# Result rows laid out by expert order within a token, with an early load and sum of the lower half

**Profiler page.** One profiled execution on the slowest core, in us unless ns is written; L12 is line 12 of the kernel. 1 busy time (PEld: TensorE's weight loads), 2 busy tenths in 40 slices (PEclk: granted clock), 3 DMA queues, 4 the chain that ended last, 5 costly groups with the idle time before them and its releaser, 6 DMA issues.

```text
span 155.6 us, 2652 instructions
## 1 busy us (share of the span) xinstructions
PE 108.7 (70%) x751; PEld 88.9 (57%) x751; DVE 81.3 (52%) x331; ACT 55.5 (36%) x145; POOL 87.6 (56%) x122
## 2 busy tenths in 40 slices
PE   6897999999999987167959999999788900000000
PEld 2277898989989886143427898869558800000000
DVE  0489799668786676647002675455453440000760
ACT  3162578686874664151005323551350500000000
POOL 4572541667686777857700477777777777730000
PEclk9999999999999999855899999999999996555555
DMA  1689971131313312133154254662543111108995
GB/s 42 207 226 392 317 255 52 41 127 38 104 54 109 119 37 104 52 104 126 52 140 136 67 144 121 190 190 56 186 112 116 36 44 51 48 30 196 228 250 137
DMA packets 16834, 19.60 MB, mean 126 GB/s; under 512 B 2352, under 2 KB 12362, under 8 KB 16822
## 3 DMA queue, kind: packets, MB, share of 16 engines
q1 hardware_dynamic: 14518, 15.19, 33.8%
q0 software_dynamic: 2304, 4.27, 8.4%
HBM read 9.27 MB, written 10.70 MB: 128 GB/s over the span
## 4 chain that ended last, share of the span: by engine, by line
POOL 27%; issue 27%; DMA 17%; DVE 12%; PE 8%; SPq 3%; POOLq 2%; ACT 1%; DVEq 0%
POOL slots L427 14%; POOL chosen L496 9%; DMA chosen<-result,dst 8%; DMA picked<-chosen 4%; SPq L347 2%; DMA xs<-slots 2%; DMA x_all<-in_L_attn_x_dram 2%; DVE result L858 1%; DVE biased L854 1%; DMA slots<-rows,slot_i 1%; PE outp L1053 1%; PE gu L1042 1%; POOL rstd L375 1%; PE outp L922 1%; POOL rstd L415 1%
## 5 line engine op out<-in xcount | busy, mean ns | idle before, releaser
L496 POOL DMA_INDIRECT chosen<-result,dst x40 | 38.9, 972 | 21.8 <-DVE result L858 12.0
L427 POOL DMA_INDIRECT slots<-rows,slot_i x32 | 31.7, 990 | 15.1 <-issue 12.4
L605 ACT ACTIVATE hidden<-gu,b1T 128x256 f32<-128x256 f32 (+1 forms) x32 | 16.5, 527 | 36.0 <-PE gu L1042 34.9
L1053 PE MATMUL outp<-we_sb,hidden 128*128 128x128 f32 x160 | 19.5, 276 | 0.0
L1053 PEld LDWEIGHTS outp<-we_sb,hidden 128*128 128x128 f32 x160 | 18.8, 192 | 0.6
L1042 PE MATMUL gu<-xsT,we_sb 128*128 128x256 f32 (+1 forms) x64 | 18.6, 434 | 0.0
L912 PE MATMUL gu<-xnT_high,w_high 128*128 128x256 f32 x56 | 17.4, 310 | 0.0
L922 PE MATMUL outp<-w_sb,prod 128*128 128x128 f32 x128 | 16.1, 279 | 0.0
L840 DVE COPY xsT<-turned 128x256 f32<-128x256 f32 (+1 forms) x16 | 7.2, 485 | 16.9 <-PE turned L1034 16.9
L913 PE MATMUL gu<-xnT_rest,w_high 128*128 128x256 f32 x56 | 15.8, 282 | 0.0
L914 PE MATMUL gu<-xnT_high,w_rest 128*128 128x256 f32 x56 | 15.8, 282 | 0.0
(11 more groups left out here) (129 smaller groups left out, 176.5 us busy)
## 6 DMA issues: line engine op xcount, KB each, us to landing
slots<-blank SPq DMA_DIRECT2D x1, 2640.0 KB, 9.6
xs<-slots SPq DMA_DIRECT2D x7, 330.0 KB, 3.0
rows_kept<-rows SPq DMA_DIRECT2D x8, 264.0 KB, 2.1
we_sb<-in_L_ffn_w_dram SPq DMA_DIRECT2D x16, 128.0 KB, 2.9
picked<-chosen SPq DMA_DIRECT2D x4, 256.0 KB, 4.4
w_sb<-in_L_attn_w_dram SPq DMA_DIRECT2D x3, 256.0 KB, 3.2
x_all<-in_L_attn_x_dram SPq DMA_DIRECT2D x4, 160.0 KB, 3.5
chosen<-result,dst POOLq DMA_INDIRECT x40
```

The source lines that it names most:

```text
L427: pool.indirect_dma_start(slots, bass.IndirectOffsetOnAxis(ap=slot_i[:, c, n:n + 1], axis=0), rows[:, c % NR, m, k, :], None, bounds_check ...
L496: pool.indirect_dma_start(chosen, bass.IndirectOffsetOnAxis(ap=dst[:, q, j:j + 1], axis=0), result[:, q, j, :], None, bounds_check=T * TOP ...
L605: act.activation(hidden[:, f, lo:hi], hid_ps[:, 2 * n + f, 0:hi - lo], ACT.Gelu, bias=b1T[:, bass.ds(NEF * e + f, 1)]).then_inc(hid_ready, 1)
L1053: mm = pe.matmul(eo_ps[:, n, j - lo, :], hidden[:, f, j * P:(j + 1) * P], we2_sb[:, q, f, :], start=(f == 0), stop=(f == NEF - 1))
```

**Starting point.**

| | us |
|---|---|
| median of 3 runs | 157.53 |
| the profiled execution, its own time | 157.24 |
| its span, first to last instruction | 155.6 |
| first of the 40 result scatters starts | 87.25 |
| last of them starts | 137.02 |
| first load of `chosen` is issued | 139.26 |
| last VectorE instruction starts | 151.48 |

**Computes.**

```python
x = x + _L0_attn_ref(_layernorm(x), w0, w1, w2)      # 8 chunks of 64 positions, decay carried on
# _L0_ffn_ref, on z = _layernorm(x):
logits = xf @ router_w + router_b
topk_p, topk_i = jax.lax.top_k(softmax(logits), 2)
topk_p = topk_p / topk_p.sum(-1)
cap = 640                                             # ceil(1.25 * 2048 * 2 / 8)
h = gelu(buf @ w1[e] + b1[e])                         # per expert, up to 640 rows
eo = h @ w2[e] + b2[e]
out = x + sum over the token's two experts of eo[row] * weight
```

**Modification.**

`chosen` becomes two halves: row token (lower) for the result of whichever of a token's two experts has the smaller number, row T + token (upper) for the other. To know which, VectorE writes the sum of the two expert numbers into a spare column of the row (`BOTH`) in the first stage; at expert e a row is upper where that sum is less than 2e (`upper`, `twice_id`). All lower rows have landed once experts 0 to 6 have. Token rows lie at the end as 16 consecutive tokens per partition, so x1 is stored to DRAM by chunk (`x1_rows`) and loaded back in that form (`x1_own`). SP and ScalarE each issue half of the pieces of the loads and stores, all over 128 partitions.

```diff
@@ -31,7 +31,7 @@
 EPS = 1e-5
 TOP = 2
 ROW = P + 4
-DEST, GATE = P, P + 1
+DEST, GATE, BOTH = P, P + 1, P + 2
 SPLIT = 3
 NOWHERE = 1.0e6
 
@@ -56,11 +56,13 @@
     HALVES = ((0, 2 * P), (2 * P, CAP))
     DOWN = ((0, 2), (2, NJ))
 
-    PIECES = [(0, 0, NC // 2), (0, NC // 2, NC), (1, 0, NC // 2 + 1), (1, NC // 2 + 1, NC)]
+    NT = T // P
+    PIECES = ((0, 5), (5, 10), (10, 13), (13, NT))
 
     slots = nc.dram_tensor("slots", [E * T, ROW], F32).ap()
     rows_kept = nc.dram_tensor("rows_kept", [NC, P, NM * TOP * ROW], F32).ap()
-    chosen = nc.dram_tensor("chosen", [T * TOP, P], F32).ap()
+    chosen = nc.dram_tensor("chosen", [TOP * T, P], F32).ap()
+    x1_rows = nc.dram_tensor("x1_rows", [B, S, D], F32).ap()
 
     with ExitStack() as ctx:
         def sb(name, shape, dt=F32):
@@ -84,6 +86,7 @@
         expert_base = sb("expert_base", [P, NM, E])
         nowhere = sb("nowhere", [P, NC * NM, E])
         dest_id = sb("dest_id", [P, NC, NM, TOP])
+        twice_id = sb("twice_id", [P, E])
         base_row = sb("base_row", [1, NM, E], BF16)
         minus_half = sb("minus_half", [P, NC * NM])
         blank = sb("blank", [P, NJ, ROW])
@@ -163,9 +166,11 @@
         biased = sb("biased", [P, NJ, P])
         result = sb("result", [P, 2, NJ, P])
 
-        picked = sb("picked", [P, NM, NC, TOP * P])
-        summed = sb("summed", [P, NM, NC, P])
-        final = sb("final", [P, NM, NC, P])
+        upper = sb("upper", [P, 2, NJ])
+        x1_own = sb("x1_own", [P, NT, P])
+        picked = sb("picked", [P, TOP, NT, P])
+        based_on = sb("based_on", [P, NT, P])
+        final = sb("final", [P, NT, P])
 
 
         gu = ps("gu", [P, 2, NF, CT])
@@ -227,8 +232,11 @@
         hid_in_psum, hid_ready, eo_in_psum = sem("hid_in_psum"), sem("hid_ready"), sem("eo_in_psum")
         biased_ready, result_ready = sem("biased_ready"), sem("result_ready")
         result_sent = [sem(f"result_sent{q}") for q in range(2)]
-        picked_loaded = [sem(f"picked_loaded{m}") for m in range(len(PIECES))]
-        summed_ready, final_ready, out_stored = sem("summed_ready"), sem("final_ready"), sem("out_stored")
+        both_ready, upper_ready = sem("both_ready"), sem("upper_ready")
+        x1_stored, x1_loaded = sem("x1_stored"), sem("x1_loaded")
+        lower_loaded = [sem(f"lower_loaded{m}") for m in range(len(PIECES))]
+        upper_loaded = [sem(f"upper_loaded{m}") for m in range(len(PIECES))]
+        based_ready, final_ready, out_stored = sem("based_ready"), sem("final_ready"), sem("out_stored")
 
         def by_expert(step):
 
@@ -267,6 +275,30 @@
 
             eng.sem_inc(settled[who], 1)
 
+        by_order = chosen.rearrange("(k p i) d -> k p i d", k=TOP, i=NT)
+        out_own = out.rearrange("b s d -> (b s) d").rearrange("(p i) d -> p i d", i=NT)
+
+        def take_lower(eng, n):
+
+            if n < 2:
+                eng.wait_ge(result_sent[0], 16 * NJ * (E // 2))
+                eng.wait_ge(result_sent[1], 16 * NJ * (E // 2 - 1))
+            lo, hi = PIECES[n]
+            eng.dma_start(picked[:, 0, lo:hi, :], by_order[0][:, lo:hi, :]).then_inc(lower_loaded[n], 16)
+
+        def take_upper(eng, n):
+
+            if n < 2:
+                eng.wait_ge(result_sent[1], 16 * NJ * (E // 2))
+            lo, hi = PIECES[n]
+            eng.dma_start(picked[:, 1, lo:hi, :], by_order[1][:, lo:hi, :]).then_inc(upper_loaded[n], 16)
+
+        def store_out(eng, n):
+
+            lo, hi = PIECES[n]
+            eng.wait_ge(final_ready, n + 1)
+            eng.dma_start(out_own[:, lo:hi, :], final[:, lo:hi, :]).then_inc(out_stored, 16)
+
         block = ctx.enter_context(nc.Block())
 
 
@@ -314,8 +346,13 @@
             for c in range(NC):
                 sp.wait_ge(rows_ready, 2 * c + 2)
                 sp.wait_ge(meta_ready, 2 * c + 2)
+                sp.wait_ge(both_ready, c + 1)
                 sp.dma_start(rows_kept[c], rows[:, c % NR].rearrange("p m k r -> p (m k r)"))\
                     .then_inc(rows_stored[c % NR], 16)
+                sp.wait_ge(x1_ready, c + 1)
+                for h in range(2):
+                    sp.dma_start(x1_rows[h::2, c * CHUNK:(c + 1) * CHUNK, :].rearrange("m s d -> s m d"),
+                                 x1_all[h * CHUNK:(h + 1) * CHUNK, c, :, :]).then_inc(x1_stored, 16)
 
 
             sp.wait_ge(dispatched, 1)
@@ -335,23 +372,21 @@
                 if not isinstance(e, int):
                     sp.wait_ge(eo_in_psum, 2 * e - 2)
                     load_expert(e, q)
+                elif e == 1:
+                    sp.wait_ge(x1_stored, 32 * NC)
+                    sp.dma_start(x1_own[:, :, :], x1_rows.rearrange("b s d -> (b s) d").rearrange("(p i) d -> p i d", i=NT))\
+                        .then_inc(x1_loaded, 16)
 
             by_expert(load_slots)(sp, E)
 
 
-            for q in range(2):
-                sp.wait_ge(result_sent[q], 16 * NJ * (E // 2))
-            by_token = chosen.rearrange("(b c s k) d -> b s c (k d)", b=B, c=NC, k=TOP)
-            for n, (m, lo, hi) in enumerate(PIECES):
-                for h in range(2):
-                    sp.dma_start(picked[h * CHUNK:(h + 1) * CHUNK, m, lo:hi, :], by_token[2 * m + h][:, lo:hi, :])\
-                        .then_inc(picked_loaded[n], 16)
-            for n, (m, lo, hi) in enumerate(PIECES):
-                sp.wait_ge(final_ready, n + 1)
-                for h in range(2):
-                    sp.dma_start(token_rows(out, 2 * m + h)[:, lo:hi, :],
-                                 final[h * CHUNK:(h + 1) * CHUNK, m, lo:hi, :]).then_inc(out_stored, 16)
-            sp.wait_ge(out_stored, 32 * len(PIECES))
+            take_lower(sp, 0)
+            take_lower(sp, 2)
+            take_upper(sp, 0)
+            take_upper(sp, 2)
+            store_out(sp, 0)
+            store_out(sp, 2)
+            sp.wait_ge(out_stored, 16 * len(PIECES))
 
 
         @block.gpsimd
@@ -398,10 +433,10 @@
             stepped(pool.iota(ints[:, 0:NM * E], pattern=[[0, NM], [T, E]], base=0, channel_multiplier=0))
             stepped(pool.tensor_copy(expert_base[:, :, :].rearrange("p m e -> p (m e)"), ints[:, 0:NM * E]))
             stepped(pool.tensor_copy(base_row[:, :, :], expert_base[0:1, :, :]))
+            stepped(pool.tensor_tensor(twice_id[:, :], expert_id[:, 0, :], expert_id[:, 0, :], ALU.add))
             for h in range(2):
                 stepped(pool.iota(ints[h * CHUNK:(h + 1) * CHUNK, :],
-                                  pattern=[[TOP * CHUNK, NC], [TOP * 2 * S, NM], [1, TOP]],
-                                  base=TOP * h * S, channel_multiplier=TOP))
+                                  pattern=[[CHUNK, NC], [2 * S, NM], [0, TOP]], base=h * S, channel_multiplier=1))
             pool.tensor_copy(dest_id[:, :, :, :].rearrange("p c m k -> p (c m k)"), ints[:, :])\
                 .then_inc(const_ready, 1)
             rstd_of(1)
@@ -420,6 +455,7 @@
                     pool.wait_ge(slots_blank, 16)
                 pool.wait_ge(rows_ready, 2 * c + 2)
                 pool.wait_ge(meta_ready, 2 * c + 2)
+                pool.wait_ge(both_ready, c + 1)
                 pool.wait_ge(slot_ready, c + 1)
                 for m in tiles:
                     for k in range(TOP):
@@ -607,6 +643,13 @@
 
             by_expert(experts)(act, E)
 
+            take_lower(act, 1)
+            take_lower(act, 3)
+            take_upper(act, 1)
+            take_upper(act, 3)
+            store_out(act, 1)
+            store_out(act, 3)
+
 
         @block.vector
         def _(dve):
@@ -679,6 +722,12 @@
                 dve.tensor_tensor(pick_all[:, c], expert_id[:, :, :].rearrange("p (m k) e -> p m k e", k=TOP),
                                   best_id[:, :, 0:TOP].rearrange("p m (k o) -> p m k o", o=1)
                                   .to_broadcast([P, NM, TOP, E]), ALU.is_equal).then_inc(pick_ready, 1)
+                if c >= NR:
+                    dve.wait_ge(rows_sent[c % NR], 16 * NM * TOP * (c // NR))
+                    dve.wait_ge(rows_stored[c % NR], 16 * (c // NR))
+                dve.tensor_tensor(rows[:, c % NR, :, :, BOTH],
+                                  best_id[:, :, 0:1].to_broadcast([P, NM, TOP]),
+                                  best_id[:, :, 1:2].to_broadcast([P, NM, TOP]), ALU.add).then_inc(both_ready, 1)
                 dve.wait_ge(pick_ready, c + 1)
                 dve.tensor_tensor(mask_all[:, c], pick_all[:, c, :, 0, :], pick_all[:, c, :, 1, :], ALU.add)\
                     .then_inc(mask_ready, 1)
@@ -846,8 +895,11 @@
                 dve.wait_ge(xs_loaded[q], 16 * pairs + 16)
                 if pairs_before(e):
                     dve.wait_ge(result_sent[q], 16 * NJ * pairs)
-                dve.tensor_copy(dst[:, q, :], xs[:, q, :, DEST]).then_inc(xs_read, 1)
+                dve.tensor_scalar(upper[:, q, :], xs[:, q, :, BOTH], twice_id[:, bass.ds(e, 1)], float(T),
+                                  ALU.is_lt, ALU.mult).then_inc(upper_ready, 1)
```

(17 more changed lines are left out.)

**Estimate beforehand.** POOL's 40 result scatters set the pace, then a 16.3 us tail bound by transfers. Terms: 148.45 + 0.2 + 0.25 + 0.35 = 149.25 span against 155.6, -6.35 us, so 157.53 - 6.35 = 151.2 us, range 149.8 to 153.8.

**After the run.** Change in run time: -3.8%.

The changed kernel takes 151.7 us at the median of four runs (151.19 to 152.41), the kernel before 157.5 us. The ratio is 0.9616, with a 95% interval of 0.9566 to 0.9667: faster by 3.8%. The forecast was 151.2 us in a range of 149.8 to 153.8, faster with 0.91. The profiled execution has a span of 150.2 us and a time of 152.14; the sum of the prediction had 149.25 for the span.

What follows compares the result with a forecast made beforehand.

Steps and rivals of the forecast that it cites:

- twice_id: Front: one more small POOL instruction among its constants, ahead of the reciprocal root; 0 to 0.26 us, 0.25 taken.
- The sum of expert numbers: First stage: VectorE's new write between pick and mask, on the path in seven chunks; 0, 0.6 or 1.5 us, 0.35 taken.
- x1 out: First stage: sixteen 64 KB stores of x1 on SP, covered by SP's waits and little-busy DMA engines; 0.
- x1 back: Near 80 us: 1.05 MB load ahead of expert 2's rows, 2.8 us, hidden by a 2.85 us reserve; 0.
- Destinations: Two more small instructions per expert, about 0.3 us, covered by POOL's list of scatters; 0.
- Last landing: End of the scatters: their packets share DMA engines with the lower loads; 0 to 1.5 us, 0.2 taken.
- Upper half: Tail: loads issued at 139.26, first two pieces landed at 143.15, four additions in 2.85 us, done at 146.0.
- Store: End: 0.1 wait, 0.35 issue, 2.0 landing and end after the last addition; 2.45 us, the stores' bytes in by then.
- old rate: Rival for the tail: transfers stay at 226 GB/s, a gain of only 3.7 us, 153.8 us; chance 0.12.
- rival of the late lower half: Lower loads let go only with the upper ones, all eight additions after 139.26; 153.8 us; chance 0.03.
- slower rival's stretch: First stage: VectorE's new write waits for an unlanded scatter or copy, 1.4 us per chunk; 160.6 us; chance 0.03.
- hold of POOL: Rival: VectorE's early sums hold POOL's last scatter, last landing 0.8 to 1.7 us later, 152.0 to 152.9; chance 0.05.

Runs made afterwards that it cites:

- one-queue kernel: Against the change: SP alone issues all loads and stores of the end, x1_own loaded behind SP's last expert load; 152.45 us, ratio 0.9602.
- two with cut transfers: The change with each end load and store cut in two: 64-partition halves, 155.12 us (0.9854); even and odd tokens, 512-byte runs, 153.22 us (0.9720).
- second profile: The change itself, unaltered, run and profiled again on the same chip as two later kernels; 152.38 us, ratio 0.965.

**Why the prediction was right, and where its terms were off.**

The bound and the mechanism were read rightly: a tail of transfers, half of whose input can be fetched under POOL's 40 scatters, and the cadence of these untouched. The time is 0.5 us from the forecast, but that is in part luck. The span is 0.95 us above its sum, and below the misses are 1.91 us in one direction and 0.96 in the other. The profiled execution's time is 1.24 above the 150.9 forecast for it; 0.3 of that lies outside the span, since the time stands 1.94 to 2.01 above it in the four runs of the change and 1.64 before. The one-queue kernel and the two with cut transfers have 1.58 to 1.69, so it goes with the form of the end; why is open. Term by term, against the first profile of the change:

- *twice_id*: 0.25 forecast, 0.18 in this profile: the reciprocal root starts at 9.99, before at 9.80, and the last dispatch scatter 0.18 later. In the second profile of the same kernel the root starts at 9.73, so a steady cost is not shown.
- *The sum of expert numbers*: 0.35 forecast, 0 measured. In one of the chunks the pick starts at 45.61 and the mask at 45.83, 0.22 apart as in the earlier trace rows, with the new write between them at 45.71, and `prod` 0.09 behind. The lower bound was the true value.
- *x1 out*: 0 forecast. The dispatch phase keeps its pace of about 6.56 us per chunk (its reciprocal roots start at 31.06, 37.62, 44.17, 50.74, 57.31, before at 30.84, 37.41, 43.97, 50.53, 57.10).
- *x1 back*: 0 forecast, 0.86 in this profile and 0 in six of eight. The step looked at expert 2, behind the load, and not at expert 0 and 1, whose transfers it runs beside. The miss is the missing bound, not the likely value, and the cause of the 0.86 is not shown. The load itself was mis-sized: it landed 7.0 us after its issue, not 2.8, and the reserve covered that too.
- *Destinations*: 0 forecast, but a scatter of 1.10 us. The later `result` comes to lie on a scatter's start: 0.12. Ten of the twelve profiles with the new instructions have one or two scatters held by a `result`, by 0.08 to 0.31 us; the one before has none.
- *Last landing*: 0.2 forecast for contention, 0.01 measured. In the second profile 0.59, from the hold.
- *Upper half*: 3.89 forecast from issue to the first `final`, 3.94 measured. The four additions 2.85 forecast, 2.50 measured, since they overlap by some 0.1 each where the old ones waited in between.
- *Store*: 2.45 forecast from the last addition to the end, 3.33 measured. This is the term that failed. The working took the landing of a lone last store and said that the bytes would be in by then. They are not: 1.05 MB start to move at 146 and fill the DMA engines to 148.9 at 350 GB/s, and the landing comes on top. The tail is still a tail of transfers, and the end had to be summed over the bytes from the first store on.

Together: -0.07 - 0.35 + 0.86 + 0.12 - 0.19 + 0.05 - 0.35 + 0.88 = +0.95, the whole difference of the spans.

The rivals. The old rate did not stay, but the reason given, nearness of rows, hid two causes, of which run length has the smaller part. The rival of the late lower half was priced at 2.6 us above the forecast and cost 3.6 when built: behind it the upper loads share the engines and the stores start later. The slower rival's stretch did not show; its place costs nothing. On the hold of POOL the prediction's evidence was read wrongly. The earlier trace rows shows that none of the 40 scatters was long, and I took it as proof that two SBUF inputs do no harm. It shows only that no scatter started inside such an instruction. The `result` at 128.16 starts just after this one:

```profile
128.09 0.97 POOL L496 DMA_INDIRECT chosen<-result,dst  x1 [0.31 <-issue]
```

The rule of the Trainium skill, "SBUF — State Buffer", section "SBUF: two separate sides", on the port pair that VectorE and GpSimd share, holds here: the last scatter was held in five of the nine profiles of kernels with early sums, by 0.19 to 0.63 us, and for the rest of one instruction at most, where the rival priced a whole one, once or twice, at 0.8 to 1.7. In one point they differ: by the Trainium skill the later of the two is blocked whichever it is, and for the whole instruction, while here VectorE starting inside a scatter lost nothing (0.82 us for the first sum, as for the first `final`), or 0.07 us at most when the two started within 0.04. A chance of 0.05 was too small.

Left open: why in some executions, the second profile of the change among them, the stretch from 57 to 65 us takes 1.0 to 1.4 us longer (five profiles; in two more the front is late because the roots start 1 us later from the first chunk on). There the granted clock is 0.50 of full speed (1.2 GHz) from 60 to 62 us, where the first profile and the kernel before have 1.00:

```profile
60.00:62.00 2.00, 2.00 (x12) 2.00 (x11) 0.00 (x0) 0.00 (x0) 1.21 (x3) 0.50 0.67 193
```

In the 2 us ahead of it TensorE was busy for 1.09 us in the second profile and for 0.93 in the first, so this does not tell them apart. It makes up much of the spread between the profiles and nothing of the gain.

**What to carry to other kernels.**

When the end of a kernel is bound by transfers, split its input by what is ready first, and fetch that part under the last compute stage; then sum the end over the bytes of loads and stores together, down to the last landing. Give each transfer all 128 partitions and long runs before adding queues. Before moving VectorE work beside GpSimd's indirect DMAs, ask whether it has two SBUF inputs and whether there is idle time for it behind them that is just as good.

**What was not expected of the hardware.**

- An indirect DMA of GpSimd that starts while a VectorE instruction with two SBUF inputs is running is held until that ends, counted from 0.12 us after its own start: 0.08 to 0.63 us here. With one input in PSUM it is not held. Where the two start within 0.04 us of each other, VectorE loses 0.02 to 0.07 us instead.
- A load of 1 MB beside the scatters goes with a delay of 3.0 to 3.7 us for what waits for a scatter's landing, in three kernels of three.
- Loads and stores in two 64-partition halves run at 240 to 262 GB/s, over 128 partitions with the same runs at 309 to 350, and with 512-byte runs at 286 to 291.
- An issue over 128 partitions with one run each takes 0.32 to 0.47 us on SP or ScalarE's queue alike.
